# A spiking layer's added spikes, written by VectorE as a step and added by GpSimd

### What is the reference?

```python
# x (2, 2048, 512), initial voltage cond (2, 512)
rates = relu(x) * 0.001
def step(voltage, rate_t):            # scanned over the 2048 positions
    for _ in range(4):
        voltage = voltage + rate_t
        spikes = floor(voltage)
        voltage = voltage - spikes
    return voltage, spikes            # spikes: those of the last substep
x = x + all_spikes / 0.001
x = x + attention(x, cond, mask)      # 16 heads, one query row for all positions, Wq Wk Wv Wt Wo
```

### Which lines change?

VectorE's mark (bf16, one each unit) and its spike addition are gone. In their place, at the chunk's end, VectorE writes the mark times the spike's height in float32 over the unit's rates, which nobody needs any more (every second element of the slot), and GpSimd adds that to the turned x. GpSimd's additions of a chunk stand in its list between the start copies of the next chunk's units; those of the last chunk stand ahead of its output additions. ScalarE's refill of a rate slot now waits for GpSimd's addition. The spike height's buffer is free again when VectorE has written the steps.

```diff
...
@@ -131,7 +130,6 @@
         PATH = 2 * CHUNK + 2
         path = cut(2 * PATH).rearrange("p (g n) -> p g n", g=2)
         left = cut((CHUNK + 2) // 2).bitcast(fp16)
-        hot = cut(G * (CHUNK + 2) // 2).bitcast(bf16).rearrange("p (g n) -> p g n", g=G)
         spilt = cut(CHUNK + 2).bitcast(u8).rearrange("p (n s) -> p n s", s=SUB)
         row_parts = pT[:, :, :].rearrange("p t n -> p (t n)")
         prob = cut(CHUNK)
...
@@ -460,6 +458,13 @@
                         pool.wait_ge(s_vp, u - 1)
                     nc.gpsimd.tensor_copy(path[:, u % 2, 1:2], begin).then_inc(s_start, 1)
 
+                def add_spikes(u):
+
+                    pool.wait_ge(s_hot, u + 1)
+                    pool.wait_ge(s_xT, u + 1)
+                    xs = xT[:, chunk_slot(u // G // NC, u // G % NC), u % G, :]
+                    nc.gpsimd.tensor_tensor(xs, xs, rate_of(u)[:, 0::2], ALU.add).then_inc(s_x1T, 1)
+
                 def unit_end(b, g):
 
                     u = (b * NC + NC - 1) * G + g
...
@@ -479,8 +484,11 @@
                 pool.wait_ge(s_steps, 1)
                 for b in range(B):
                     for c in range(NC):
+                        u0 = (b * NC + c) * G
                         for g in range(G):
                             unit_start(b, c, g)
+                            if u0:
+                                add_spikes(u0 - G + g)
                             if c == NC - 1 and g:
                                 unit_end(b, g - 1)
                         if c == NC - 1:
...
@@ -489,6 +497,8 @@
                             compare_masks(c)
                         if (b, c) == (1, 2):
                             fill(1)
+                for g in range(G):
+                    add_spikes(UNITS - G + g)
                 add_rows(0)
                 add_rows(1)
 
...
@@ -507,7 +517,7 @@
                         u = (b * NC + c) * G + g
                         act.wait_ge(s_pin, u + 1)
                         if u >= RING:
-                            act.wait_ge(s_rs, u - RING + 1)
+                            act.wait_ge(s_x1T, u - RING + 1)
                             if carried((u - RING) // G):
                                 act.wait_ge(s_vend, carries(u - RING))
                         nc.scalar.activation(rate_of(u).rearrange("p (n two) -> p n two", two=2),
...
@@ -709,14 +719,6 @@
                 def steps_of(u):
                     return cnt[:, u // G % 2, u % G:u % G + 1]
 
-                def mark_step(u):
-
-                    dve.wait_ge(s_cnt, u + 1)
-                    if u >= G:
-                        dve.wait_ge(s_x1T, u - G + 1)
-                    nc.vector.tensor_scalar(hot[:, u % G, :], left[:, :], steps_of(u), None,
-                                            ALU.is_equal).then_inc(s_hot, 1)
-
                 def voltage_before(u):
 
                     dve.wait_ge(s_cnt, u + 1)
...
@@ -739,6 +741,15 @@
                     dve.wait_ge(s_rs, u + 1)
                     nc.vector.scalar_tensor_tensor(rate_of(u)[:, 1::2], left[:, 0:CHUNK], steps_of(u),
                                                    rate_of(u)[:, 0::2], ALU.is_lt, ALU.mult).then_inc(s_late, 1)
+
+                def raise_step(u):
+
+                    dve.wait_ge(s_spk, u // G + 1)
+                    dve.wait_ge(s_rs, u + 1)
+                    if carried(u // G):
+                        dve.wait_ge(s_late, carries(u))
+                    nc.vector.tensor_scalar(rate_of(u)[:, 0::2], left[:, 0:CHUNK], steps_of(u), spk[:, u % G:u % G + 1],
+                                            ALU.is_equal, ALU.mult).then_inc(s_hot, 1)
 
                 def spiking_step(k):
 
...
@@ -754,7 +765,7 @@
                     link(nc.vector.scalar_tensor_tensor(nvlt[:, :], vpre[:, :], 1.0, vpre[:, :], ALU.is_ge,
                                                         ALU.subtract))
                     if k:
-                        dve.wait_ge(s_x1T, k * G)
+                        dve.wait_ge(s_hot, k * G)
                     nc.vector.tensor_scalar(spk[:, :], vpre[:, :], 1.0, PER_SPIKE, ALU.is_ge,
                                             ALU.mult).then_inc(s_spk, 1)
 
...
@@ -770,15 +781,6 @@
                     nc.vector.scalar_tensor_tensor(low, nvlt[:, :], -0.25, top, ALU.mult,
                                                    ALU.subtract).then_inc(s_pre, 1)
 
-                def add_spikes(u):
-
-                    dve.wait_ge(s_spk, u // G + 1)
-                    dve.wait_ge(s_hot, u + 1)
-                    dve.wait_ge(s_xT, u + 1)
-                    xs = xT[:, chunk_slot(u // G // NC, u // G % NC), u % G, :]
-                    nc.vector.scalar_tensor_tensor(xs, hot[:, u % G, 0:CHUNK], spk[:, u % G:u % G + 1], xs, ALU.mult,
-                                                   ALU.add).then_inc(s_x1T, 1)
-
                 def chunk(b, c):
 
                     k = b * NC + c
...
@@ -789,16 +791,12 @@
                     for g in range(1, G):
                         scan_path(b, c, g)
                         count(u0 + g - 1)
-                        if g > 1:
-                            mark_step(u0 + g - 2)
                         voltage_before(u0 + g - 1)
                         rate_at(u0 + g - 1)
                     between(b, c, 0)
                     count(u0 + G - 1)
-                    mark_step(u0 + G - 2)
                     voltage_before(u0 + G - 1)
                     rate_at(u0 + G - 1)
-                    mark_step(u0 + G - 1)
                     between(b, c, 1)
                     spiking_step(k)
                     if carried(k):
...
@@ -806,7 +804,7 @@
                         for g in range(G):
                             rates_after(u0 + g)
                     for g in range(G):
-                        add_spikes(u0 + g)
+                        raise_step(u0 + g)
                     between(b, c, 2)
 
                 def time_vector():
```

More of the change, by code:

```diff
@@ L19, in spiking_residual_attention @@
     fp16 = mybir.dt.float16
-    bf16 = mybir.dt.bfloat16
     ALU = mybir.AluOpType
@@ L41, in spiking_residual_attention @@
     NEG = -3.4028234663852886e38
-    ARENA = 13230
+    ARENA = 12202
     RING = 8
```

### What does the profiler show before the change?

One profiled execution on the slowest core, in us unless ns is written; L12 is line 12 of the kernel. 1 busy time (PEld: TensorE's weight loads), 2 busy tenths in 40 slices (PEclk: granted clock), 3 DMA queues, 4 the chain that ended last, 5 costly groups with the idle time before them and its releaser, 6 DMA issues. The chain is left out here.

```text
span 302.8 us, 3390 instructions
## 1 busy us (share of the span) xinstructions
PE 153.8 (51%) x1131; PEld 104.2 (34%) x1131; DVE 236.9 (78%) x448; ACT 144.0 (48%) x215; POOL 89.3 (29%) x88
## 2 busy tenths in 40 slices
PE   3598397170770280576181058622835068999100
PEld 2387295140640150454020045212623044456000
DVE  2999999978999999999839992699759940732880
ACT  4516989079965952137064057890386014122000
POOL 5005016201441775010000000020025200996890
PEclk9999855687596577575558557965796659999755
DMA  6999900704003001200000000000000000155682
GB/s 155 382 409 399 354 9 1 277 0 139 2 4 136 2 1 41 98 0 3 0 0 0 0 0 3 0 1 0 2 0 0 0 2 0 58 222 215 229 306 89
DMA packets 13701, 26.80 MB, mean 89 GB/s; under 512 B 616, under 2 KB 2800, under 8 KB 13168
## 3 DMA queue, kind: packets, MB, share of 16 engines
q1 hardware_dynamic: 13680, 26.55, 24.0%
HBM read 18.16 MB, written 8.39 MB: 88 GB/s over the span
## 5 line engine op out<-in xcount | busy, mean ns | idle before, releaser
L700 DVE TENSOR_TENSOR_SCAN arena<-arena,vend 128x1024 f32<-128x1024 f32 x24 | 55.7, 2342 | 22.3 <-ACT arena L531 13.2
L461 POOL COPY arena<-vend 128x1 f32<-128x1 f32 x24 | 12.2, 510 | 145.4 <-ACT arena L531 108.4
L203 PE MATMUL pin<-ident,xn 128*128 128x128 f32 x128 | 30.8, 402 | 36.3 <-ACT xT L520 34.7
L531 ACT ACTIVATE arena<-arena 128x2056 uint8<-128x2056 f32 x24 | 46.0, 1916 | 6.1 <-DVE arena L740 4.1
L203 PE MATMUL pbk<-ident,xT 128*128 128x128 f32 x192 | 40.3, 368 | 5.9 <-DMA xT<-in_L_cond_Wt_dram 3.3
L447 POOL TENSOR_TENSOR xn<-xn,arena 128x512 f32<-128x512 f32 x24 | 33.2, 1426 | 25.1 <-ACT arena L601 25.1
L513 ACT ACTIVATE arena<-pin 128x1024 f32<-128x1024 f32 x32 | 33.6, 1051 | 13.6 <-PE pin L203 13.6
L203 PEld LDWEIGHTS pin<-ident,xn 128*128 128x128 f32 x128 | 22.5, 208 | 44.9 <-ACT xT L520 38.6
L203 PEld LDWEIGHTS pbk<-ident,xT 128*128 128x128 f32 x192 | 31.6, 193 | 13.9 <-issue 6.3
L717 DVE TENSOR_SCALAR arena<-arena,cnt 128x514 bf16<-128x514 f16 x32 | 26.6, 830 | 0.0
L214 PE MATMUL pAP<-xT,U 128*32 128x128 f32 x256 | 13.8, 385 | 20.8 <-DVE xT L779 14.1
(11 more groups left out here) (130 smaller groups left out, 229.9 us busy)
## 6 DMA issues: line engine op xcount, KB each, us to landing
xn<-in_x_dram SPq DMA_DIRECT2D x7, 1024.0 KB, 7.7
xn<-in_mask_SxS_bk_dram SPq DMA_DIRECT2D x4, 1024.0 KB, 14.7
out_dram<-xn SPq DMA_DIRECT2D x4, 1024.0 KB, 4.3
out_dram<-xn SPq DMA_DIRECT2D x7, 512.0 KB, 2.8
xn<-in_x_dram SPq DMA_DIRECT2D x4, 256.0 KB, 4.0
xT<-in_L_cond_Wt_dram SPq DMA_DIRECT2D x1, 1024.0 KB, 8.8
xT<-in_L_cond_Wq_dram SPq DMA_DIRECT2D x1, 1024.0 KB, 12.9
wk_sb<-in_L_cond_Wk_dram SPq DMA_DIRECT2D x1, 1024.0 KB, 20.6
```

The source lines that it names most:

```text
L203: last = nc.tensor.transpose(dst[:, i * P:(i + 1) * P], s, ident[:, :])
L531: nc.scalar.activation(spilt, rest_of(u).unsqueeze(2).to_broadcast([P, CHUNK + 2, SUB]), ACT.Copy, accum_out=vend[:, k, g:g + 1]).then_inc ...
L700: nc.vector.tensor_tensor_scan(path[:, u % 2, 2:PATH], rate_of(u), rate_of(u), begin, ALU.add, ALU.add).then_inc(s_path, 1)
```

### How fast was the old version?

| | |
|---|---|
| median of 3 runs | 304.31 us (303.07 to 305.09) |
| profiled execution, its own time | 304.68 us |
| its span in the trace | 302.8 us |
| granted TensorE clock, mean | 0.727 |
| busy: VectorE (DVE) | 236.9 us, 78%, 448 instructions |
| busy: TensorE matmul (PE) | 153.8 us, 51% |
| busy: ScalarE (ACT) | 144.0 us, 48% |
| busy: GpSimd (POOL) | 89.3 us, 29%, 88 instructions |

### Faster or slower?

Run time went up by 6.3%.

The kernel after takes 322.98 us (median of 4 runs, 321.08 to 325.38) beside 303.69 us for the kernel before in the same comparison: ratio 1.0633, interval 1.0549 to 1.0717. The span of its profiled execution is 323.7 us (before: 302.8), the granted TensorE clock 0.712 in the mean (0.727). The profiled execution of the kernel after was the longest of its four.

A forecast was written before the change was run, and what follows sets the result against it. VectorE, busy 78% of the span, was taken to bound the kernel. The terms -8.6 - 1.5 + 15 + 2 + 9 + 3 gave about +19 us, shaded to +16 because some waits hide each other: 320 us, range 304 to 332.

The forecast's parts named there:

- The four waits behind the mask additions: VectorE's marks waiting about 3.6 us behind GpSimd's mask addition: not counted as gain, since the voltage instruction should wait there instead.
- the opposite case: GpSimd's additions overlap VectorE freely and the four collisions vanish with the marks: about 290 us; faster by over 1% given 0.13.
- The additions block VectorE: Some 28 GpSimd additions inside the next chunk each block VectorE 0.5 to 1.1 us: +15 us over six later chunks.
- The mask additions pushed back: GpSimd's three mask additions are pushed back by the new spike additions: some +2 us.
- The marks give 8.6 us: Removing 32 marks from VectorE, each holding it about 0.27 us, saves 8.6 us.
- The raised step in place of the spike addition: VectorE writes the raised step instead of adding the spike: saves another 1.5 us on the path, an estimate.
- The late turned x: GpSimd's additions stand behind start copies, so TensorE takes chunk (0,3) up about 16 us later; VectorE's carry comes 9 us later.
- Four serial additions at the end: At the kernel's end, four GpSimd additions one after another cost +3 us.

### Why was the prediction right on the whole, and where a term missed?

The main cause of the measured 6.3%: GpSimd's new addition reads SBUF, and while it does, VectorE's scans, its voltage instruction (the voltage before the spike) and its rate instruction (the rate there), which all read two SBUF tensors, stand still, and the other way round. With the addition replaced by two fills of nearly the same length, which read nothing, in the same places of GpSimd's list, the kernel took 306.2 us, 0.6% over the kernel before, instead of 323.0 us. Busy time of those two-input instructions fell from 150.1 to 137.3 us, and the scans' waits for the carry from 31.5 to 28.7 us. A second and smaller part is the order of GpSimd's list: with the additions kept, but all four ahead of the next chunk's start copies, the kernel was 3.7% slower instead of 6.3%. The two overlap: fills in that order gave 305.5 us, 0.05% over before.

- *The four waits behind the mask additions are not won, as the next instruction also reads two SBUF tensors.* Right. With the additions put back on VectorE and the marks gone, the voltage instruction behind a mask addition took up to 4.68 us and the 32 voltage instructions 15.1 us more than before; the marks had lost 15.3 us there. This is the step that matters most against the opposite case: the page before shows 26.6 us of marks, and it is tempting to count them all as won. The Trainium skill has the rule behind this step in "SBUF — State Buffer", section "Who interferes with whom": a VectorE instruction with two SBUF inputs contends with a GpSimd instruction that reads SBUF, and not with one that only writes it. By that rule the additions block and the fills don't; the runs agree (scans of 2588 ns in the mean beside the additions, 2342 ns beside the fills).
- *The additions block VectorE by 0.5 to 1.1 us each, +15 us outside chunk (1,0).* Right in kind and near in size. Replaced by fills they gave back 16.9 us of span, 16.0 us of it outside chunk (1,0); that includes the serial additions at the end, which had a term of their own. A held voltage instruction took 1.01 us instead of 0.75 us, two scans in a row 5.58 instead of 4.59 us; so one addition cost 0.3 to 1.0 us directly, and 0.40 us in the mean of the 32 (150.1 - 137.3 us), less than I took. Part of the rest is that the scans waited 2.8 us longer for the carry than beside fills.
- *The mask additions pushed back, +2 us.* Too large, as far as the instructions behind them show: two voltage and two rate instructions were held by 16.1 us in all (4.60, 5.00, 5.00 and 4.48 us, less 0.75 us each), the four marks before by 15.3 us.
- *The marks give 8.6 us.* This step failed in its size. The mark spaced VectorE's instructions by 0.27 us, but it also filled a pause of 0.12 us in which the voltage instruction waits for the count's sum. Without the mark, count to voltage is 0.70 us instead of 0.86 us: 0.16 us a mark, 5 us in all. This is most of why the rewrite with the addition on VectorE came out 1.2% slower, where I had expected no loss.
- *The raised step in place of the spike addition gives 1.5 us on the path.* Not separately measured. Four raised steps alone take 1.9 us against 2.7 us for four spike additions; held by GpSimd's additions they took 3.98 us in chunk (0,3) and 3.87 us in the last chunk.
- *The late turned x moves the carry in chunk (1,0) by 9 us.* Right in mechanism, too large. TensorE took chunk (0,3) up 14.6 us late (I had said 16), and the stage from chunk (1,0)'s first scan to (1,1)'s grew by 4.4 us, from 31.7 to 36.1 us. With all four additions ahead of the next chunk's start copies it was 34.3 us, with fills ahead 31.4 us. What I sized wrong is the slack on the way from the take-up to the carry. The rows, first before, then after, show the q product's turned rows on TensorE, VectorE's masking of them by head, and TensorE's product of that:

```profile
137.18 0.47 PE L998 MATMUL pM<-ident,rows 128*128 128x128 f32 x1 [0.39 <-ACT rows L561]
150.01 0.28 DVE L832 TENSOR_TENSOR qsel<-pM,headmask 128x128 f32<-128x128 f32 x1
150.35 1.93 PE L242 MATMUL pY<-wk_sb,qsel 128*32 128x512 f32 x8 [7.73 <-DVE qsel L832]
```
```profile
156.54 0.33 PE L996 MATMUL pM<-ident,rows 128*128 128x128 f32 x1 [0.39 <-ACT rows L571]
156.90 0.29 DVE L830 TENSOR_TENSOR qsel<-pM,headmask 128x128 f32<-128x128 f32 x1 [1.44 <-PE pM L996]
160.88 1.94 PE L240 MATMUL pY<-wk_sb,qsel 128*32 128x512 f32 x8
```

  Before, the turned rows lay ready for 12.8 us, because VectorE's masking stands in its list behind the chunk's spike additions; after, only for 0.4 us. From take-up to turned rows it took 11.1 us instead of 12.4 us, with the q product at 1.08 us instead of 1.93 us. So the masking came only 0.65 us later within the stage (26.03 instead of 25.38 us behind its first scan). Most of the 4.4 us comes behind it: TensorE went from the masking's start to its product in 4.0 us instead of 0.3 us, for the turning of the next units' x, which had been done in the slack before, now stood between.
- *Four serial additions at the end, +3 us.* Right: from the spike's height to TensorE's take-up it was 246.05 - 243.22 = 2.8 us before and 264.26 - 257.93 = 6.3 us after, so 3.5 us more.
- Not foreseen: the tail (the second batch's attention), which the diff doesn't touch, grew by 2.7 us. There TensorE ran at a lower granted clock, 0.67 against 0.83 in its first 12 to 14 us.

So the total (+19 by the terms, +16 as forecast, +19.3 measured) owes part of its closeness to luck, to errors that cancel: the marks 3.5 us too much gain, chunk (1,0) 4.6 us too much loss, the tail 2.7 us not seen.

The opposite case, that GpSimd's additions overlap VectorE freely and the four collisions vanish, had both halves wrong: no trace here shows an addition run through beside a scan, and none shows the waits gone.

### What carries over to other kernels?

An operation moved from VectorE to GpSimd is free only if the two engines don't want the same thing at once. In this kernel VectorE's stream is scans and two-tensor instructions out of SBUF, and a GpSimd instruction that reads SBUF stops them: an addition of 1.3 us cost about half a microsecond of the kernel's time (17 us for 32). Before counting a wait as won because its instruction goes, look at the next instruction: if it needs the same thing, it inherits the wait. And a short instruction that stands in another's pause is worth less than its spacing (0.16 us instead of 0.27 us here).

### What did the runs show of the hardware that was not expected?

A lone GpSimd copy of one element a partition stood for 5.51 us, from the raised steps through two scans, in the kernel after, while additions that came to the border of two scans got in between them:

```profile
99.88 5.51 POOL L459 COPY arena<-vend 128x1 f32<-128x1 f32 x1 [8.36 <-ACT arena L541]
105.34 1.28 POOL L466 TENSOR_TENSOR xT<-xT,arena 128x512 f32<-128x512 f32 x1
```

The shortest of these copies took 0.18 us. The two scans beside this one took 4.57 us, undisturbed. Which of the two engines gets the next turn was not settled by these runs.

The number of inputs alone did not decide what was held. The count, which reads one tensor, took 0.66 us beside additions and alone; the raised step, which also reads one, was held by additions (3.98 us for four in chunk (0,3)) and even by fills (3.00 us), against 1.9 us alone.

TensorE's granted clock in the tail went with when it had taken up the chunk before the last. The busy time by stretch, kernel after and kernel before (us, TensorE busy, granted clock, DMA share, GB/s):

```profile
236.50:264.20 27.70, 7.28 (x65) 0.62 0.00 0
264.20:278.30 14.10, 12.58 (x106) 0.67 0.01 1
```
```profile
223.00:246.00 23.00, 6.29 (x29) 0.64 0.00 0
246.00:258.00 12.00, 10.46 (x106) 0.83 0.01 1
```

In the two kernels with GpSimd's work between the start copies (the additions, or the fills in their place), TensorE took up chunk (1,2) only 12 to 13 us ahead of (1,3) (252.50 and 264.26 us in the kernel after), the tail's first stretch ran at 0.64 to 0.67, and the tail lasted 59.4 us. In the other four it took (1,2) up 25 to 27 us ahead, the clock was 0.78 to 0.85, and the tail lasted 56.6 to 57.7 us. That the late take-up of (1,2) is what lowered the clock fits all six kernels, but was not isolated.
